# Two graph-attention layers: fixed edge chunks with moving node ranges in place of fixed node tiles

## The diff under test

A step no longer belongs to a tile of 125 nodes but to a chunk of 1792 sorted edges (14 slots of 128), with the node range of 128 that begins at its first destination; a chunk that spans more nodes takes further steps. There are 112 chunks a layer. The partial sums of the last node are handed to the next step by a product with a one-column "heir" matrix. The largest logit of each run of edges is found by scans: forward and backward within a partition, then over partitions on transposed ends, and back. The transposed one-hot is compared by VectorE from a row of destinations that a DMA broadcasts to all partitions, in place of transposes on TensorE. Edge fields and marks are prepared once, by GpSimd, and stored in DRAM; the lists of steps are made ahead of the dense stage. ScalarE weights the last 4 of 14 slots.

```diff
-    IN_RUN = E // TILES // P + 1
-    SLOTS = IN_RUN + 1
-    PARTS = [(0, 3), (3, 8), (8, 14), (14, SLOTS)]
+    SLOTS = 14
+    CH = SLOTS * P
+    CHUNKS = -(-E // CH)
+    PARTS = [(0, 4), (4, 7), (7, 10), (10, SLOTS)]
+    DVE_PARTS = 3
...
# SyncE, each step: instead of four loads of indices
+    sp.dma_start(edge[u][:]..., edges[bass.ds(chunk, 1)]...)
+    sp.dma_start(dst_b[u % 2][:], dst_row[bass.ds(chunk, 1), :].broadcast_to([P, CH]))
+    sp.dma_start(mark[u][:]..., marks[bass.ds(chunk, 1), :].broadcast_to([H, 4 * P]))
...
# GpSimd, once, ahead of the dense stage's stores (some twenty operations, ten of them on [113, 1792])
+    then(nc.gpsimd.tensor_tensor(e[:, :, E_FIRST, :], first, d, ALU.subtract))
+    then(nc.gpsimd.tensor_tensor(e[:, :, E_LAST, :], d, final, ALU.subtract))
...
# GpSimd, each step
-    for t in range(IN_RUN):
-        gather(t, s["lo_landed" if t < HALF else "hi_landed"][u])
-    with nc.gpsimd.If(more_ > 0):
-        gather(IN_RUN, s["more_landed"][u])
+    pool.wait_ge(s["sum_done"], t.done(4))
+    pool.wait_ge(s["edge_landed"][u], t.landed(16))
+    for j in range(SLOTS):
+        nc.gpsimd.indirect_dma_start(out=G[u][:, j, :], ..., in_=table[L][0:N, :], ...)
...
# ScalarE, each step (gone: move_onehotT, spread_last, widen_onehot, begin_row, move_state)
+    weigh_last(now)       # 4 slots x 4 heads, one activation each
+    move_actT(earlier)
+    shares(before)        # exp, 4 scaled copies of the handed-over part, 4 of the own row
+    exponentials(after)
+    store(earlier)
+    gelu(before)
...
# VectorE, each step
+    one_hots_of_nodes(after)  # onehotT (bf16) = dst_b (int16) compared with node, 1792 a partition
+    logit_parts(after)        # 4 small operations
+    weigh(now, 0)             # 4 slots
+    residual(earlier)
+    take_values(after)
+    weigh(now, 1)             # 3 slots
+    scan_runs(after)          # two scans of 60
+    weigh(now, 2)             # 3 slots
+    one_hots_of_edges(after)  # f32, 1792 a partition
+    run_maxima(after)
+    scan_partitions(after)    # two scans of 128 on 4 partitions
+    node_shares(before)       # 14 small operations
+    logits_of_edges(after)
+    falls(after)              # 6 small operations
+    node_means(before)
...
# TensorE, each step (gone: transpose_onehot, runs_to_nodes, last_to_nodes, add_bias,
# and the two products of scaled and begin with ident at the end of the sum)
+    logits_to_edges(after)
+    transpose_act(earlier)
+    sum_up(now, 0)
+    ends_to_rows(after)       # two transposes
+    sum_up(now, 1)
+    next_rows(earlier)
+    sum_up(now, 2)
+    carries_back(after)       # two transposes of 4 rows
+    sum_up(now, 3)
+    hand_over(now)            # heir x total, 128x264
```

More of the change, by code:

```diff
@@ L84, in two_layer_graph_attention @@
         G = [rows_all[:, u] for u in range(NB)]
-        spare = rows_all[0:EP].rearrange("p u t c -> p (u t c)")
-        dst_all = spare[:, 0:EW].bitcast(I32)
-        below = spare[:, EW:EW + -(-(TILES + 1) * SAMPLES // 2)].bitcast(BF16).rearrange("p (n a) -> p n a", a=SAMPLES)
+        G4 = [g.rearrange("p t (h c) -> p t h c", h=H) for g in G]
+        CR = CHUNKS + 1
+        spare = rows_all[0:CR].rearrange("p u t c -> p (u t c)")
+        edges_c = spare[:, 0:5 * CH].rearrange("c (p f t) -> c p f t", f=5, t=SLOTS)
+        dst_c = spare[:, 5 * CH:6 * CH].bitcast(I32)
+        src_c = spare[:, 6 * CH:7 * CH].bitcast(I32)
+        cap_c = spare[:, 7 * CH:8 * CH]
         ident = sb("ident", [P, P])
@@ L102, in two_layer_graph_attention @@
         w_ext = sb("w_ext", [P, 2, KC, ROW])
[L103 to L117, removed]
+        bias = sb("bias", [P, 2, HC])
+        row_c = sb("row_c", [CR, CH], I16)
+        marks_c = sb("marks_c", [CR, 4, P])
+        before_i = sb("before_i", [CR, 1], I32)
+        before_f = sb("before_f", [CR, 1])
+        base_i = sb("base_i", [1, CR], I32)
+        base_f = sb("base_f", [1, CR])
+        bases = sb("bases", [P, CR])
+        gap = sb("gap", [P, CHUNKS])
+        gap_i = sb("gap_i", [P, CHUNKS], I32)
+        windows = sb("windows", [P, CHUNKS])
+        upto = sb("upto", [P, CHUNKS])
+        prior = sb("prior", [P, CHUNKS])
         step_no = sb("step_no", [P, 2])
         step_no_i = sb("step_no_i", [P, 2], I32)
-        pick = sb("pick", [HALF_STEPS, 2, TILES])
-        picked = sb("picked", [HALF_STEPS, 2, TILES])
-        tile_of = sb("tile_of", [HALF_STEPS, 2])
+        pick = sb("pick", [HALF_STEPS, 2, CR])
+        picked = sb("picked", [HALF_STEPS, 2, CR])
+        chunk_of = sb("chunk_of", [HALF_STEPS, 2])
         inside = sb("inside", [HALF_STEPS, 2])
         nth = sb("nth", [HALF_STEPS, 2])
[L127 to L131, removed]
+        until = sb("until", [HALF_STEPS, 2])
+        F_BASE, F_HEIR, F_CHUNK, F_CLAMP = range(4)
+        field = sb("field", [HALF_STEPS, 4, 2])
+        steps = sb("steps", [P, 4, 2 * STEPS])
+        T_CHUNK, T_BASE, T_CLAMP = range(3)
+        steps_i = sb("steps_i", [P, 3, 2 * STEPS], I32)
         quads_f = sb("quads_f", [P, 1])
@@ L167, in two_layer_graph_attention @@
[L167 to L197, removed]
+        edge = [sb(f"edge{u}", [P, 5, SLOTS]) for u in range(NB)]
+        mark = [sb(f"mark{u}", [H, 4, P]) for u in range(NB)]
+        dst_b = [sb(f"dst_b{k}", [P, CH], I16) for k in range(2)]
+        self_row = [sb(f"self_row{u}", [P, ROW]) for u in range(NB)]
@@ new lines, in two_layer_graph_attention @@
+        x_row = [sb(f"x_row{u}", [P, D]) for u in range(NB)]
+        dloc = sb("dloc", [P, SLOTS])
+        node = sb("node", [P, 1])
+        onehot = [sb(f"onehot{k}", [P, SLOTS, P]) for k in range(2)]
+        onehotT = [sb(f"onehotT{k}", [P, SLOTS, P], BF16) for k in range(2)]
+        logit_p = sb("logit_p", [P, 3, 2, H], BF16)
+        logit_r = sb("logit_r", [P, 2, H])
+        PITCH = SLOTS + 1
+        turn = sb("turn", [P, H * PITCH + 1])
+        value = sb("value", [P, 2, H, PITCH])
@@ new lines, in two_layer_graph_attention @@
+        ahead = sb("ahead", [P, H, PITCH])
+        behind = sb("behind", [P, H, PITCH])
+        run_max = sb("run_max", [P, H, PITCH])
+        RP = P + 3
+        runs = sb("runs", [H, 2 * RP])
+        carry = sb("carry", [H, 2, P])
+        of_node = sb("of_node", [P, 2, H, SLOTS])
+        known = sb("known", [P, H, SLOTS])
+        reach = sb("reach", [P, 2, H, SLOTS])
+        reached = sb("reached", [P, H, SLOTS])
+        pre = sb("pre", [P, 2, H, SLOTS])
+        logit = sb("logit", [P, 2, H, SLOTS])
@@ new lines, in two_layer_graph_attention @@
+        fall = sb("fall", [P, H, SLOTS])
+        weight_1 = sb("weight_1", [P, H])
+        weight_r = sb("weight_r", [P, H])
+        mean_max = sb("mean_max", [P, H])
+        absent = sb("absent", [P, H])
+        edge_max = sb("edge_max", [P, H])
+        node_z = sb("node_z", [P, 3, H])
+        node_l = sb("node_l", [P, 3, H])
+        node_d = sb("node_d", [P, 2, H])
+        no_old = sb("no_old", [P, H])
+        old_max = sb("old_max", [P, H])
+        least_max = sb("least_max", [P, H])
@@ new lines, in two_layer_graph_attention @@
+        share = sb("share", [P, 2, H])
+        old_part = sb("old_part", [P, H, C + 1])
+        own_part = sb("own_part", [P, H, C])
+        total = sb("total", [P, H, HW])
+        weight = sb("weight", [P, H])
+        inv = sb("inv", [P, H])
+        summed = sb("summed", [P, H, C])
+        mean_o = sb("mean_o", [P, HC])
+        heir = sb("heir", [P, P])
+        act_o = [sb(f"act_o{k}", [P, D]) for k in range(2)]
+        act_oT = sb("act_oT", [P, KC, P])
+        row1 = sb("row1", [P, ROW])
@@ L234, in two_layer_graph_attention @@
+        s = {n: sem(n) for n in step_sems}
+        s["weighted"] = [sem(f"weighted{k}") for k in range(DVE_PARTS)]
+        for n in "edge_landed mark_landed self_landed x2_landed landed".split():
             s[n] = [sem(f"{n}{u}") for u in range(NB)]
-        stored, dst_copied = sem("stored"), sem("dst_copied")
-        from_one = [normed, hnT_done, rows_done, hnT_copied, rows_copied, s["onehotT_done"], s["onehotT_copied"],
-                    s["weighted"]] + [s[n] for n in step_sems + buffer_sems]
+        s["dst_landed"] = [sem(f"dst_landed{k}") for k in range(2)]
@@ new lines, in done, with landed, pipeline, run @@
+            def done(self, back):
+                at = self.at + NB + 1 - back
+                if at not in self.counts:
+                    value = self.k + (NB + 1 - back)
+                    self.counts[at] = value if isinstance(value, int) else self.eng.snap(value)
+                return self.counts[at]
+            def landed(self, each):
+                return self.i * each + each
+        def pipeline(eng, body):
+            rounds_ = eng.value_load(rounds[0:1, 0:1], min_val=CHUNKS // NB - 1, max_val=STEPS // NB - 1)
+            for L in range(2):
+                def run(r, first, counts, n=4, skip=0):
```

(222 more changed lines are left out.)

842 lines of the change are left out of this document (345 added, 497 removed).

## The computation

```python
def _gat_layer(h_in, W, a_s, a_d, b, src, dst, n):
    h = (h_in @ W).reshape(n, Hh, Cc)
    alpha_s = jnp.sum(h * a_s, axis=-1)
    alpha_d = jnp.sum(h * a_d, axis=-1)
    e = jax.nn.leaky_relu(alpha_s[src] + alpha_d[dst], 0.2)
    m = jax.lax.stop_gradient(jax.ops.segment_max(e, dst, num_segments=n))
    ex = jnp.exp(e - m[dst])
    alpha = ex / jax.ops.segment_sum(ex, dst, num_segments=n)[dst]
    out = jax.ops.segment_sum(h[src] * alpha[:, :, None], dst, num_segments=n)
    return out.reshape(n, Hh * Cc) + b
...
src = jnp.concatenate([edge_index[0], loops])   # self loops
dst = jnp.concatenate([edge_index[1], loops])
h = jax.nn.gelu(_gat_layer(x, W0, ...), approximate=False)
h = jax.nn.gelu(_gat_layer(h, W1, ...), approximate=False)
...
h = jnp.maximum(_layernorm(x), 0.0)
out = x + _L0_gnn_ref(h, edge_index, ...)
```

## The kernel as it stood

| | before |
|---|---|
| time, median of 3 runs | 4654.81 us (4642.91 to 4676.57) |
| profiled execution, span | 5957.1 us |
| PE busy | 3813.7 us (64%) |
| VectorE (DVE) busy | 3236.2 us (54%) |
| ScalarE (ACT) busy | 2461.5 us (41%) |
| GpSimd (POOL) busy | 3373.0 us (57%) |
| DMA | 537.34 MB, mean 90 GB/s |

### Its profile

The page is one execution under the profiler, slowest core; times in us unless marked ns, Lnnn a source line. Parts: engine busy times, 40 slices in busy tenths (PEclk is TensorE's granted clock), DMA queues, the critical chain, the costliest instruction groups (busy, mean ns, idle before and its releaser), DMA issues.

```text
span 5957.1 us, 77814 instructions
## 1 busy us (share of the span) xinstructions
PE 3813.7 (64%) x21038; PEld 2903.7 (49%) x21038; DVE 3236.2 (54%) x9122; ACT 2461.5 (41%) x5419; POOL 3373.0 (57%) x3304
## 2 busy tenths in 40 slices
PE   6266766766666766666654656667666765576666
PEld 5255545545545544554443444455445544454444
DVE  6265555555555555555544555555555555555555
ACT  4144444444444444444442344344334434433444
POOL 1455556566555565665535565555655655665554
PEclk9677777777777777778776777767676777777777
DMA  5333333333333333333323333333333333333332
GB/s 166 92 80 87 84 88 90 84 90 93 85 87 86 87 90 86 88 88 85 89 68 81 93 92 92 93 91 92 99 90 90 96 89 90 95 95 92 89 92 67
DMA packets 354816, 537.34 MB, mean 90 GB/s; under 512 B 172011, under 2 KB 247555, under 8 KB 354748
## 3 DMA queue, kind: packets, MB, share of 16 engines
q0 software_dynamic: 159648, 452.46, 28.1%
q1 hardware_dynamic: 167788, 56.86, 4.0%
q10 hardware_dynamic: 27344, 27.61, 1.5%
HBM read 497.44 MB, written 40.82 MB: 90 GB/s over the span
## 4 chain that ended last, share of the span: by engine, by line
another core or an unknown queue 34%; DVE 29%; PE 18%; issue 13%; ACT 4%; ACTq 1%; DVEq 1%; DMA 0%; POOL 0%; SPq 0%; POOLq 0%
PE bank L1082 8%; DVE rows_all L890 8%; DVE cands L841 3%; DVE onehot L777 3%; PE bank L1060 2%; PE bank L1052 1%; DVE ev L871 1%; PE bank L1006 1%; ACT onehotT L494 1%; ACT begin L533 1%; PE bank L1044 1%; PE bank L1113 1%; ACT spread L509 1%; PE bank L1097 1%
## 5 line engine op out<-in xcount | busy, mean ns | idle before, releaser
L426 POOL DMA_INDIRECT rows_all<-table,src_i x3248 | 3343.1, 1029 | 2377.7 <-issue 1134.4
L1082 PE MATMUL bank<-rows_all,onehot_f 128*125 128x260 f32 x6800 | 2049.6, 450 | 194.1 <-issue 174.2
L1082 PEld LDWEIGHTS bank<-rows_all,onehot_f 128*125 128x125 f32 x6800 | 1460.4, 222 | 583.8 <-issue 308.3
L1044 PE MATMUL bank<-ident_b,onehot 128*125 128x128 bf16 x3400 | 428.5, 290 | 1060.9 <-DVE onehot L777 811.6
L890 DVE TENSOR_TENSOR rows_all<-rows_all 128x768 f32<-128x768 f32 (+2 forms) x800 | 1018.9, 1293 | 0.7 <-ACT rows_all L522 0.7
L1044 PEld LDWEIGHTS bank<-ident_b,onehot 128*125 128x125 bf16 x3400 | 356.0, 194 | 1200.8 <-issue 955.3
L871 DVE TENSOR_REDUCE ev<-bank 128x136 f32<-128x408 f32 x200 | 116.4, 582 | 1265.2 <-remote 1212.0
L841 DVE TENSOR_REDUCE cands<-bank 125x4 f32<-125x512 f32 x400 | 257.7, 687 | 586.5 <-remote 500.6
L522 ACT ACTIVATE rows_all<-ce 128x68 f32<-128x68 f32 x200 | 51.5, 257 | 1264.9 <-DVE ce L883 1082.9
L1070 PE MATMUL bank<-logit_p,onehotT 125*128 125x24 bf16 x3400 | 141.7, 175 | 620.1 <-DVE logit_p L866 388.0
L494 ACT ACTIVATE onehotT<-bank 125x1024 bf16<-125x1024 bf16 (+1 forms) x600 | 431.9, 766 | 201.7 <-PE bank L1044 91.9
(11 more groups left out here) (160 smaller groups left out, 4654.2 us busy)
## 6 DMA issues: line engine op xcount, KB each, us to landing
rows_all<-table,src_i POOLq DMA_INDIRECT x3248
self_row<-table SPq DMA_DIRECT2D x200, 128.9 KB
table<-row ACTq DMA_DIRECT2D x100, 128.9 KB
table<-row POOLq DMA_DIRECT2D x24, 528.0 KB, 3.4
x_row<-in_x_dram SPq DMA_DIRECT2D x100, 125.0 KB
out_dram<-y_out ACTq DMA_DIRECT2D x100, 125.0 KB
xg<-in_x_dram SPq DMA_DIRECT2D x24, 512.0 KB, 3.6
src_i<-src_pad SPq DMA_DIRECT2D x200, 8.0 KB
```

The source lines that it names most:

```text
L426: nc.gpsimd.indirect_dma_start(out=G[u][:, t, :], out_offset=None, in_=table[L], in_offset=bass.IndirectOffsetOnAxis(ap=src_i[u][:, t:t + ...
L1044: last = nc.tensor.transpose(to[:, (j - r) * P:(j - r + 1) * P], onehot[:, j, :], ident_b[:])
L1082: last = nc.tensor.matmul(bank[5][0:NT, 0:HC + H], onehot_f[t.half][:, j, :], G[t.u][:, j, 0:HC + H], start=(j == 0), stop=False)
```

## On the chip

Change in run time: -2.8%.

The kernel after takes 4522.34 us, median of 4 runs (4519.66 to 4527.14), against 4652.19 us for the kernel before, by now the median of 4; the ratio is 0.9717, 95% interval 0.9691 to 0.9744. The point forecast was 4570 us.

A forecast was written before the change was run, and what follows sets the result against it. The prediction took GpSimd's row gathers to bound the kernel before, with VectorE coming level after the change: 224 steps x 19 = 4255, plus about 195 us ahead of the first gather and 120 us of drains, 4570 us, range 4410 to 4800.

The forecast's parts named there:

- Gathers bound the kernel before, at 1.33 us each: Edge layers, kernel before: GpSimd's row gathers set the time; 3248 gathers give 4320 us, 4650 us with start and drains.
- the profiled execution is longer because other engines stall in it: Kernel before: 4650 us is the time measured without the profiler; under it, engines other than GpSimd stall.
- 112 gathers fewer, 150 us less: Edge layers: 112 steps a layer with 14 gathers each, 3136 in all, saving 150 us at 1.33 us each.
- TensorE's savings are off the bound: Edge steps: TensorE loses one-hot transposes, run and spread products and three matmuls a step, without bearing on the bound.
- VectorE at 17 to 18 us a step, 1 us of waits for ScalarE, comes level with the gathers at about 19 us: Edge steps after: VectorE's busy time plus waits matches 14 gathers, 18.6 us at the mean; 224 x 19 = 4255 us.
- The small operations: VectorE's edge step: some fifteen added operations of 0.15 to 0.3 us each.
- The second one-hot of 1792 elements: VectorE's edge step: an added one-hot, listed among its new work without a time of its own.
- The weighting: VectorE's edge step: it loses 7 of 17 slots of weighting, from 5.2 to about 3.2 us a step.
- 195 us ahead of the first gather, 120 us of drains: Outside the steps: step lists move ahead of the dense stage, GpSimd's edge fields delay it; some 60 us drain each layer.
- The other side: VectorE's longer chain at 20 us or more, 4795 us: Edge steps: VectorE becomes the bound over 24 more steps, 224 x 20 + 315 = 4795 us; slower by over 1% 0.28.

## Review

### Why the prediction was right

The main cause of the measured outcome is that the change issues 112 gathers fewer (3136 for 3248) while GpSimd's gathers bound the kernel on both sides of it, each at about the same price of 1.35 us. Undisturbed profiles split the two kernels so (the left column is from the kernel before with half of its sum's products left out, which took the same time, 4656.25 against 4657.92 us, and all gathers):

The price runs from the start of one gather to the start of the next; a drain is the time from a layer's last gather to the next layer's first, or to the end.

| us | before | after |
|---|---|---|
| ahead of the first gather | 209.5 | 209.0 |
| gathers, without the gap between the layers | 4380.7 | 4227.5 |
| gap between the layers | 34.2 | 39.5 |
| behind the last gather | 31.8 | 41.7 |
| span | 4656.1 | 4517.7 |

4380.7 / 3248 and 4227.5 / 3136 are both 1.35 us. The gathers give 153 us, longer drains take back 15. The number fell because the slots are fuller: 1568 gathers of 128 rows a layer for 200000 edges, in place of 1624. Nothing else in the large diff moved the time by more than those 15 us. That the price is alike on both sides is luck: part of it is hold-up by VectorE, whose operations the change rewrote (322 us of hold-up in the kernel before with half of the sum's products, 309 in the kernel after), and the prediction carried it over without a reason.

- *Gathers bound the kernel before, at 1.33 us each; the profiled execution is longer because other engines stall in it.* Right about the bound. One gather a step left out took the kernel before from 4657.9 to 4401.8 us; 1600 of 3400 sum products left out changed nothing (ratio 0.9996), and in that kernel GpSimd stood only for issue once the gathers had begun, but for the 34 us between the layers. That the sum came to the measured 4650 us is in part luck: the gathers cost 4381 us, not 4320 (1.33 was read from the disturbed profile; undisturbed it is 1.349), and the drains 66, not 120. The stalls are in the disturbed profile; why it has them stays open.
- *112 gathers fewer, 150 us less.* Right: 153 us by the table, and with 112 gathers added, of rows that nobody reads, the kernel after took 4641.65 us, 0.3% less than the kernel before.
- *TensorE's savings are off the bound.* Right: the kernel before with 1600 of its sum products left out took 4656.25 us, the same.
- *VectorE at 17 to 18 us a step, 1 us of waits for ScalarE, comes level with the gathers at about 19 us.* This is the step that failed, without spoiling the sum. In the stretch from 1200 to 2200 us VectorE was busy 745 us, 13.9 us of a step of 18.7, and it waited some 4 us a step for rows to land. The small operations were priced too high (fifteen of 0.15 to 0.3 us, so 2.3 to 4.5): the fourteen of the nodes' shares took 1.8 us together, since independent ones started 0.07 to 0.12 us apart. The second one-hot of 1792 elements, which the prediction gave no price, took 0.67 us. The weighting came out as forecast, 3.1 us for 3.2. Where the rest of the 3 to 4 us lay can't be said, as the prediction doesn't list its other terms. For ScalarE's shares VectorE waited 9.5 us in all 224 steps, not 1 us in each: ScalarE waited itself, 1650 us in all, for VectorE. The step came out at 18.9 us (4227.5 / 224) because 14 gathers do, not because VectorE did.
- *195 us ahead of the first gather, 120 us of drains.* 209 and 81 us. With the 27 us of the step (224 x 19, put at 4255, against 4228 measured) this makes the 50 us between forecast and span. So the change was forecast at some 80 us and came to 130: the gathers' 150 us were forecast to be half eaten up by VectorE, and weren't.
- *The other side: VectorE's longer chain at 20 us or more, 4795 us.* It had more than 4 us of room. Even 178 us more work on VectorE, in the kernel with 14 small comparisons in place of a large one, came with a faster kernel.

What the prediction didn't ask is what the price is made of. Of 1.348 us in the kernel after, 0.945 is a gather alone and 0.30 issue; the remaining 0.10 is VectorE, from off the path. In the trace of the kernel after, 222 gathers began while the f32 one-hot (one operation, two tensor inputs, 2.05 us) was running; with 0.82 us of it left on average they took 0.69 us longer, and each by the rest of the operation less about 0.12 us. 660 began during the weighting (also two inputs) and took 0.20 us longer. These two make 286 of the 309 us of hold-up. 721 began while VectorE ran nothing, and lost 0.4 us together. Replacing the one-hot by 14 one-input operations of 0.28 us took 121 us off, though gathers that began during one of these still lost 0.10 us. It isn't enough that VectorE is busy: in the kernel before with half of the sum's products, 200 gathers began during reductions of 0.68 us that read a PSUM bank, with 0.34 us of them left on average, and lost 0.002 us each. The Trainium skill, "SBUF — State Buffer", section "SBUF: two separate sides", has VectorE and GpSimd share a port pair under an exclusive lock, for VectorE's operations in a two-port mode or with two SBUF inputs (the latter only against a GpSimd operation that reads SBUF, where the gather's indices lie here): whichever starts first gets the pair "for the whole instruction", and the other blocks. The trace agrees for the gathers: the hold-up follows the rest of VectorE's operation, and 219 gathers that began up to 0.05 us ahead of the one-hot lost 0.001 us. It doesn't agree the other way round: those 219 one-hots weren't held by the gather that ran before them, at 2.046 us each against 2.02 for the two that met no gather.

### What to carry to other kernels

Where an engine that issues descriptors has only its issue gap in front of every instruction, the time is a count times a price: count the instructions first, padding included, and read the price from a stretch in which nothing waits. A profiled execution that is much longer than the timed ones hides this; one variant with a little less of a suspected work, timed, shows it. Then look at what stretches the single instruction: an engine far from the critical path can lengthen it, and many short operations there can be worth more than one long one, even if they take that engine longer (636 us for 458 here). Whether one input in place of two matters as well wasn't tested.

### What the runs showed of the hardware that wasn't expected

- The profiled execution of the kernel before took 1302 us longer than its timed ones, with stalls of up to some 30 us on several engines. Without 1600 of its sum products the same kernel was profiled at 4656.1 us, its timed value; but so was one with all of its matmuls and 200 gathers fewer, at 4387.4 us (timed 4389 to 4405). So the number of matmuls alone doesn't bring the stalls on, and their cause stays open.
- A bf16 comparison of 1792 int16 elements with a column took 0.67 us, one of 1792 f32 elements with two inputs 2.05 us.
